# Softmax of a self-attention: sixteen exponentials, one for each head, with bias and accumulated sum, in place of one over all heads

### What does this kernel compute?

```python
x = x + xattn(_layernorm(x), ctx_1024, ...)     # scores, clip to +-11, softmax over 1601 rows
x = x + attn(_layernorm(x), Wq, Wk, Wv, Wo)
x = x + ffn(_layernorm(x), ...)

# in attn: 16 heads of 64, 4 key/value heads, s = 64
scale = jnp.float32(D) ** (-0.5)
scores = jnp.einsum('bkgqd,bkpd->bkgqp', qg, k) * scale
scores = jnp.where(causal, scores, jnp.float32(-1e+30))
probs = jax.nn.softmax(scores, axis=-1)
out = jnp.einsum('bkgqp,bkpd->bkgqd', probs, v).reshape(b, H, s, D)
```

### What was edited?

The instruction that subtracts the maximum from all of `att` is replaced by a small one that makes `att_bias`, the maximum times minus the scale, for each head. ScalarE then takes the exponential of each head by itself, with that bias, and has the sum over the head accumulated into `att_sum`: heads 0 to 7 in slot 23, heads 8 to 15 in slot 24. VectorE's separate sum goes away, and the reciprocal moves from slot 24 to slot 25. It is done for 15 of the 16 pairs.

```diff
+        att_bias = sb("att_bias", [128, HEADS])
...
-                    if it.front and i == 23:
+                    if it.front and i in (23, 24):
                         act.wait_ge(shifted, r + 1)
-                        nc.scalar.activation(att_heads, att_heads, ACT.Exp, scale=HEAD_DIM ** -0.5).then_inc(att_exp_ready, 1)
+                        for h in range(8 * (i - 23), 8 * (i - 23) + 8):
+                            last = nc.scalar.activation(att_heads[:, h, :], att_heads[:, h, :], ACT.Exp, scale=HEAD_DIM ** -0.5,
+                                                        bias=att_bias[:, h:h + 1], accum_out=att_sum[:, h:h + 1])
+                        last.then_inc(att_exp_ready, 1)
...
                         nc.vector.reduce_max(att_max[:, :], att_heads, AX).then_inc(max_ready, 1)
                         dve.wait_ge(max_ready, r + 1)
-                        nc.vector.tensor_tensor(att_heads, att_heads, att_max[:, :].unsqueeze(2).broadcast_to([128, HEADS, TOKENS]),
-                                                ALU.subtract).then_inc(shifted, 1)
-                    if it.front and i == 24:
-                        dve.wait_ge(att_exp_ready, r + 1)
-                        nc.vector.reduce_sum(att_sum[:, :], att_heads, AX).then_inc(att_sum_step, 1)
-                        dve.wait_ge(att_sum_step, r + 1)
+                        nc.vector.tensor_scalar(att_bias[:, :], att_max[:, :], -HEAD_DIM ** -0.5, None, ALU.mult).then_inc(shifted, 1)
+                    if it.front and i == 25:
+                        dve.wait_ge(att_exp_ready, 2 * r + 2)
                         nc.vector.reciprocal(att_rsum[:, :], att_sum[:, :]).then_inc(att_sum_ready, 1)
                     if it.front and i == 25:
                         dve.wait_ge(att_sum_ready, r + 1)
```

More of the change, by code:

```diff
@@ L539, in perceiver_kernel @@
         att_exp_ready = sem("att_exp_ready")
-        att_sum_step = sem("att_sum_step")
         att_sum_ready = sem("att_sum_ready")
```

### What does the profiler show before the change?

How to read it: one execution, slowest core, us unless ns; L and a number is a source line. 1 busy time by engine, 2 the same in 40 slices (tenths; PEclk the granted TensorE clock), 3 DMA queues, 4 the chain that set the end, 5 groups by cost and what they waited for, 6 DMA issues and landing times.

```text
span 1612.8 us, 22897 instructions
## 1 busy us (share of the span) xinstructions
PE 1558.7 (97%) x7926; PEld 1269.9 (79%) x7926; DVE 1367.1 (85%) x2584; ACT 1150.1 (71%) x1483; POOL 700.4 (43%) x704
## 2 busy tenths in 40 slices
PE   7899999999999999999999999999999999999995
PEld 6677878788888878877788888878887888888874
DVE  5788897989989798897989989798897989988774
ACT  3676777767777777777767877777777767777753
POOL 3543435444534544344445334544334445334302
PEclk9999999999999999999999999999999999999997
DMA  4011100111100111110111100111110111100000
GB/s 161 22 37 35 37 24 13 38 36 38 34 18 22 36 37 35 39 33 4 38 36 38 34 20 21 36 37 35 39 35 3 38 36 38 34 17 1 17 1 4
DMA packets 20966, 50.72 MB, mean 31 GB/s; under 512 B 4170, under 2 KB 12531, under 8 KB 20467
## 3 DMA queue, kind: packets, MB, share of 16 engines
q1 hardware_dynamic: 20850, 49.25, 9.3%
HBM read 47.95 MB, written 1.17 MB: 30 GB/s over the span
## 4 chain that ended last, share of the span: by engine, by line
PE 75%; DVE 11%; ACT 7%; issue 5%; POOL 1%; POOLq 0%; ACTq 0%; DVEq 0%
PE out_ps L1314 27%; PE score_ps L1314 27%; DVE p_lo L1007 4%; PE bank_a L1409 3%; ACT p_hi L829 2%; PE bank_b L1365 2%; PE bank_b L1398 2%; PE bank_a L1478 2%; DVE q_lo L1058 1%; DVE att_sum L1141 1%; ACT q_hi L868 1%; ACT L922 1%; ACT L862 1%; DVE expo L1187 1%; PE bank_a L1417 1%
## 5 line engine op out<-in xcount | busy, mean ns | idle before, releaser
L922 ACT ACTIVATE expo<-score_ps 128x1024 f32<-128x1024 f32 (+1 forms) x416 | 427.5, 1028 | 260.1 <-PE score_ps L1314 259.2
L1007 DVE TENSOR_TENSOR p_lo<-expo,p_hi 128x1024 fp32r<-128x1024 f32 (+1 forms) x416 | 548.7, 1319 | 16.2 <-ACT p_hi L829 15.5
L829 ACT CAST p_hi<-expo 128x1024 fp32r<-128x1024 f32 (+1 forms) x416 | 434.4, 1044 | 48.9 <-DVE expo L1187 37.8
L1187 DVE TENSOR_SCALAR expo<-expo 128x1024 f32<-128x1024 f32 (+1 forms) x416 | 330.8, 795 | 95.6 <-ACT expo L922 95.5
L276 POOL TENSOR_SCALAR ctx<-ctx,neg_mean,rstd 128x127 f32<-128x127 f32 (+1 forms) x416 | 334.4, 817 | 3.5
L1314 PE MATMUL score_ps<-q_hi,xt_hi 128*128 128x512 f32 (+1 forms) x832 | 296.3, 437 | 1.4 <-DVE q_lo L1058 1.4
L1314 PE MATMUL out_ps<-p_hi,xh_hi 128*128 128x512 f32 (+1 forms) x832 | 264.3, 399 | 12.7 <-DVE p_lo L1007 10.0
L1314 PE MATMUL score_ps<-q_lo,xt_hi 128*128 128x512 f32 (+1 forms) x832 | 260.5, 394 | 0.0
L1314 PE MATMUL score_ps<-q_hi,xt_lo 128*128 128x512 f32 (+1 forms) x832 | 258.9, 392 | 0.0
L1314 PE MATMUL out_ps<-p_lo,xh_hi 128*128 128x512 f32 (+1 forms) x832 | 258.5, 392 | 0.0
L1314 PE MATMUL out_ps<-p_hi,xh_lo 128*128 128x512 f32 (+1 forms) x832 | 257.3, 390 | 0.0
(11 more groups left out here) (305 smaller groups left out, 1869.4 us busy)
## 6 DMA issues: line engine op xcount, KB each, us to landing
ctx<-in_ctx SPq DMA_DIRECT2D x32, 768.0 KB
shared<-recip_row SPq DMA_DIRECT2D x30, 512.0 KB, 3.7
kept_sb<-in_kept SPq DMA_DIRECT2D x1, 1412.0 KB
once_sb<-in_once SPq DMA_DIRECT2D x1, 1161.0 KB, 8.1
project_sb<-in_project SPq DMA_DIRECT2D x1, 1090.0 KB, 5.1
ctx<-in_ctx SPq DMA_DIRECT2D x32, 32.5 KB
xq<-in_x SPq DMA_DIRECT2D x16, 64.0 KB, 4.1
res<-in_x SPq DMA_DIRECT2D x16, 64.0 KB, 3.8
```

The source lines that it names most:

```text
L829: nc.scalar.copy(p_hi[i % P_BUFFERS][0:m, :], e_buffer(parity, i)[0:m, :]).then_inc(p_hi_ready, 1)
L922: nc.scalar.activation(e_buffer(it.parity, i)[0:m, :], score_ps[i % 2][0:m, :], ACT.Exp).then_inc(exp_ready, 1)
L1007: nc.vector.tensor_tensor(p_lo[k][0:m, :], e_buffer(parity, i)[0:m, :], p_hi[k][0:m, :].bitcast(f32), ALU.subtract).then_inc(p_lo_ready, 1)
L1187: nc.vector.tensor_scalar(e, e, float(np.exp(-CLIP)), float(np.exp(CLIP)), ALU.max, ALU.min).then_inc(clipped, 1)
```

### How long did it take before?

| | before |
|---|---|
| time, median of 3 runs | 1615.66 us (1615.45 to 1616.49) |
| the profiled execution's own time | 1614.56 us |
| span of the profiled execution | 1612.8 us, TensorE clock granted 0.991 |
| busy PE, DVE, ACT, POOL | 97%, 85%, 71%, 43% |
| ACT exponential of `att` (L911), 128x1024 | 15 times, mean 1059 ns, idle before it 28.8 us in all, ended by DVE's subtraction |
| DVE maximum of `att` (L1135) | 15 times, 1207 ns |
| DVE subtraction of the maximum (L1137) | 15 times, 1225 ns |
| DVE sum of `att` (L1141) | 15 times, 1206 ns |
| PE out_ps waiting for DVE p_lo | 10.0 us in 30 waits |

### What was expected?

TensorE was taken to bound the stretch; ScalarE's added load delays it 1.8 us in each of 15 iterations, 27 us, cut to 24 for VectorE waits that vanish elsewhere. Predicted 1640 us, range 1613 to 1662.

### What happened to the run time?

The kernel now needs 1.2% more time.

| | before | after |
|---|---|---|
| time, median | 1616.08 us (1615.45 to 1616.94) | 1636.01 us (1635.75 to 1636.61) |
| ratio to before | | 1.012, 95% interval 1.0108 to 1.0132 |
| span of the profiled execution | 1612.8 us | 1634.0 us |
| busy PE, DVE, ACT, POOL | 97%, 85%, 71%, 43% | 96%, 82%, 74%, 40% |

What follows compares the result with a forecast made beforehand.

Steps and rivals of the forecast that it cites:

- VectorE's relief: On VectorE: the change takes about 2.3 us an iteration away, subtraction 1.225 and sum 1.206, less one tiny instruction.
- TensorE bounds the stretch and can't catch up: Between the softmax's slots: TensorE idles only 0.29 and 0.24 us, for VectorE's p_lo, so has next to no time to catch up.
- A head costs 0.38 us: On ScalarE: 0.21 us per 64-column biased exponential plus 0.17 for its sum; 3.0 us for eight heads, twice.
- The delay reaches TensorE through the exponential of tile 24 and p_lo of tile 23: Tile 24's exponential ends at 695.7, tile 23's p_lo at 698.0; the weighing begins 1.8 us late, in each of 15 iterations.
- the scores of the next pair's tile 0: On TensorE: these scores, begun at 694.44 before, wait 1.3 us for the exponential of tile 24.
- the two listed waits: TensorE's idle times of 0.29 and 0.24 us for VectorE's p_lo, 0.53 us, which vanish if ScalarE keeps its dates.
- 686.3 reckoned: On ScalarE: the softmax exponentials can begin 1.1 us earlier, at about 686.3, since VectorE has less to do.
- 24 us in all: Whole kernel: 15 iterations times 1.8 us is 27 us, a little off for vanishing VectorE waits; slower by over 0.2%: 0.80.
- the way to the other side: ScalarE: free sum, heads 0.21 us apart, two waits of 0.53 us vanish in 15 iterations, 1608 us; faster by over 0.2%: 0.12.

### Why was the prediction right, and where its terms were off?

The main cause of the 19.9 us is ScalarE's time for the softmax: sixteen small exponentials, each with a read of the accumulator, take 16 x 0.333 = 5.3 us of the engine in each iteration where one instruction took about 1 us, and they stand in its order ahead of the tiles' exponentials and p_hi. VectorE makes p_lo from these, and TensorE, the bound of the kernel, waits for p_lo: 22.8 us in 31 waits against 10.0 us in 30 before. With nothing changed but the accumulated sum left out the kernel took 1614.1 us. With one exponential over all heads and neither subtraction nor sum it took 1600.3 us. So the change has two parts of opposite sign: VectorE's relief by 2.3 us an iteration is worth about 16 to 17 us of time by itself, and ScalarE's load then takes 36 us (1636.0 - 1600.3), of which the accumulator's reads take 22 and the splitting into sixteen the other 14. The parts hang together: with ScalarE's load and no relief, the separate sum behind the exponentials, the kernel took 1670.7 us, 53 above before.

Point by point, what the prediction said:

- *TensorE bounds the stretch and can't catch up.* Right. Counted from slot 23's q projection, TensorE with the change was 1.11 us behind when it weighed tile 23 and still 1.14 us behind 11 us later; the iteration was 1.19 us longer.
- *A head costs 0.38 us: 0.21 for a small biased exponential and 0.17 for the sum, as one more small instruction.* Right that the sum is an instruction of its own, wrong in both sizes: 0.24 and 0.09 us, 0.333 in all. Over 16 heads that is 0.75 us too much. The Trainium skill, "ScalarE: Activation LUTs", section "What ACT_TABLE_LOAD costs", states about 280 ns + 0.833 ns a column for an ACTIVATE, such as this exponential, whose bias is a pointer, and an overlap of about 93 ns with its neighbour. From these an estimate for 64 columns is 333 ns, and 0.24 us from start to start. The trace agrees: 339 ns and 0.241 us a head in the kernel without the sum.
- *The delay reaches TensorE through the exponential of tile 24 and p_lo of tile 23, 1.8 us an iteration.* The path was right, the size too high. With a head at 0.333 us the same sum gives 1.8 - 0.75 = 1.05 us; measured were 1.11. It passed over a nearer way: tile 22's p_lo stands behind q_lo in VectorE's order, and q_lo waits for a q_hi behind the heads. The first and larger wait, 0.97 us, is there, and the scores of the next pair's tile 0, which were expected to wait 1.3 us, had no listed wait. The wait of 0.97 us did not make tile 23 later: ScalarE had no idle time from the first head to past the p_hi of tile 23, and this p_hi is what tile 23's p_lo waited for. But with the heads put behind the tile's work it is the one wait that is left, and tile 23 is weighed 1.04 us later than with one exponential and VectorE's relief alone.
- *VectorE's relief: only the two listed waits, 0.53 us, could vanish, and 3 us in all were taken off for it.* The relief was much undervalued as a separate term: alone it made the kernel 17 us faster (1600.3 against 1617.4), 1.1 us an iteration. It did not spoil the sum, since ScalarE's delay was reckoned from the time at which the smaller VectorE instruction would release it (686.3 reckoned; measured, on the clock of the kernel before, 691.53 - 692.55 + 687.40 = 686.38) and from TensorE's dates in the kernel before, so that most of the relief was in the dates already.
- *24 us in all, 1640 us; the way to the other side 1608 us, if the sum costs nothing and heads follow at 0.21 us.* Measured 19.9 us, 1636.0 us. That 24 came so near is in part luck: with the measured price of a head the same sum gives 15 x 1.05 = 16 us, less the 3 taken off for waits that vanish 13, so the too dear head made up for that deduction, which was in the dates already, and for the loss in the tail. The kernel with heads at 0.24 us and no sum took 1614.1 us against 1617.4, so the way to the other side existed, with 3 us to win and not 8, and its condition, a free sum, was what failed.
- *Not foreseen:* about 2.4 us once in the tail, where TensorE waits directly for the last changed softmax, which now ends later (3.8 us in place of 1.4).

The load's place was as important as its size. With the same instructions put behind the tile's exponential and p_hi in slots 23 and 24 the kernel took 1619.0 us, 17 us less. Whether a better place for all three (heads, q_hi, the tile's work) would keep all of VectorE's relief was not tried.

### What carries over to other kernels?

Work that is moved to an engine with idle time is not free if it stands in that engine's fixed order ahead of what the bounding engine will ask for next: lay its length into the order, instruction by instruction, and look for the first deadline that it misses, also by way of a third engine. Splitting one instruction of 1024 columns into sixteen of 64, to get a bias and a sum for each, pays 0.333 us for each piece; it is worth it only where the engine has that time between two deadlines. And a wait of the bounding engine is to be read from the distances between starts, since the listed idle time (0.29 and 0.24 us) was half of what vanished with it by the weighing of tile 23 (1.02 us).

### What was not expected of the hardware?

- An accumulated sum on ScalarE is a second instruction, ACTIVATION_READ_ACCUMULATOR, which the trace shows at 0.19 us but which takes only 0.09 us between its neighbours: (2.67 - 1.93) / 8.
- A listed wait of TensorE of 0.29 us moved the start behind it by 0.45 us (0.29 + 0.62 - 0.46), since pairs of matmuls of 0.62 us start 0.46 us apart in the stream and the idle time is counted from the end of the pair ahead. Behind the wait the first pair took 0.73 us, and 0.57 us to the start of the next in place of 0.46, at the same granted clock of 1.00: 0.11 us more, so 0.56 us in all.
